# Source one-hots by eight compares with a number per partition in place of one compare of two tensors

## The chip, the cores and the metric

The kernel runs on one core of a Trainium2 chip. The metric is the device time of one launch in microseconds. The time before is a median of three runs.

## The reference

A graph of 3125 nodes and 100,000 edges, sorted by destination, goes through four layers, each with a layer norm and a ReLU in front and added to its input. The change touches only the first, a graph filter. For each node it needs the number of edges that arrive and, three times over, a sum over edges:

```python
deg = segment_sum(ones_like(dst), dst)
d_invsqrt = power(clip(deg, 1.0, None), -0.5)[:, None]
h = THETA[0] * feat
for k in range(1, len(THETA)):
    agg = segment_sum((feat * d_invsqrt)[src], dst)
    feat = feat - agg * d_invsqrt
    h = h + THETA[k] * feat
```

The kernel does not gather for this. It counts how many edges go from each source to each destination, as a matrix of 3200 by 3200 numbers, and then each sum over edges is a product of matrices. The other three layers (attention with eight heads, three relational convolutions with four edge types, and a last attention) come after it and are not touched.

## The kernel before

The program is a row of blocks; all engines meet at the end of each. The block `sort_count_filter` ranks the edges by source (VectorE), sends each edge's record to its place in a list by source, in DRAM (GpSimd), counts the edges (VectorE, TensorE, ScalarE), and applies the filter (`filter_stages`: TensorE multiplies, VectorE adds up). The next block is the second layer; it reads the list by source.

**The sends.** `send_edges` (line 403) issues 784 indirect DMAs from GpSimd, each with one record of four numbers for each of 128 partitions, as soon as the places are known. GpSimd has nothing else to do in this block after its tables, and it ends its part with a wait for all of these DMAs.

**Counting.** The edges are taken in tiles of 128, a tile in 128 partitions. Destinations are cut into 25 windows of 128, and a window into 8 blocks of 16. A *visit* is a pair of a tile and a block of destinations that some of its edges reach. For a visit, two one-hot matrices are made with 128 rows, one for each edge: `hot_aj` (trace name `hot_block`, 128x400) marks at once the high part of the edge's source (25) and its destination within the block (16), and `hot_s` (`hot_low_src`, 128x128) marks the low part of its source. Their product on TensorE, 128x400, is added to one of eight PSUM banks, one for each block of the window. Keys for the first are in `key` (float32), the low parts of the sources in `low_src` (bf16), a column for each visit; both are made by `prepare`, once, ahead of counting.

**The order.** Visits go in half turns of `BATCH` = 8, and each of `HALVES` = 2 halves of the buffers takes one half turn, so VectorE can be up to two half turns ahead of TensorE. For a half turn, `one_hots` waits for `s_used`, makes eight `hot_aj` with one instruction each (line 1143), and then all eight `hot_s` with one instruction (line 1145), which raises `s_hot`. `sums` on TensorE waits for `s_hot`, does eight matmuls (line 1171) and raises `s_used`. At the end of a window, ScalarE copies the eight banks (line 1190), and TensorE begins the next window as banks come free. There are 142 half turns in this graph.

The two forms of compare on VectorE are these: `tensor_scalar` compares one tensor with one number for each partition, read from a column; `tensor_tensor` compares two tensors, here both read with a repeat, 8 numbers spread over 128 places and 128 places repeated 8 times.

**What follows in the block.** `degrees` on VectorE (lines 1042 to 1076) makes the degrees from tables, with runs of `tensor_scalar` (line 1055, 128x640) among its instructions. Then the filter: 3750 matmuls of line 2781, updates of lines 2729 and 2741 on VectorE, and beside them VectorE works for later layers (lines 1342, 1345 and 1529, for example).

Of the kernel before, what the change touches and what calls it, by code (L numbers as in the profile page):

```python
# [4 lines left out]
F32 = mybir.dt.float32  # L5
I32 = mybir.dt.int32
BF16 = mybir.dt.bfloat16
ALU = mybir.AluOpType
# [4 lines left out]
P = 128  # L13
# [41 lines left out]
class Chain:  # L55
# [3 lines left out]
    def __init__(self, engine, sem):  # L59
        self.engine, self.sem, self.n = engine, sem, 0  # L60
# [61 lines left out]
def bc(ap, shape):  # L122

    return ap.to_broadcast(shape)
# [714 lines left out]
BATCH = 8  # L839
HALVES = 2  # L840
TURN = BATCH * HALVES
VISITS = -(-(TE + BLOCKS + W * (TURN - 1)) // P) * P
# [3 lines left out]
class BlockCounts:  # L846
# [6 lines left out]
    def __init__(self, k, const, rows):  # L853
        self.k, self.rows = k, rows
        f16 = mybir.dt.float16
        C7 = TILE_COLS // P
        self.at_aj = k.sb(const, "block_iota", [P, W, J], f16)
        self.visit_no = k.sb(const, "visit_iota", [P, VISITS], f16)
        self.tile_at = k.sb(const, "tile_numbers", [P, C7])
        self.vals = k.sb(const, "tile_values", [P, 4, TILE_COLS], BF16)  # L860
        self.up = k.sb(const, "tiles_up", [P, 2, P], BF16)
        self.down = k.sb(const, "degrees_down", [P, 2, P])
        self.one16 = k.sb(const, "one_row", [1, P], BF16)
        self.last_f = k.sb(const, "tile_last", [P, C7])
        self.near_d = k.sb(const, "degree_iota", [P, self.DEG_PARTS * P], f16)
        self.level = k.sb(const, "level_starts", [P, 3])
        self.deg_level = k.sb(const, "degree_levels", [P, W])
        self.key = k.sb(const, "visit_key", [P, VISITS])
        self.low_src = k.sb(const, "visit_low_src", [P, VISITS], BF16)
        self.table = k.sb(const, "visit_banks", [1, VISITS // BATCH], I32)  # L870
        self.group_i = k.sb(const, "window_groups", [1, W + 1], I32)
        self.iota16 = k.sb(const, "count_iota", [P, P], BF16)
        self.zero = k.sb(const, "count_zero", [1, PSUM_BANK], BF16)
        self.full = k.sb(const, "full_tiles", [P, 2, 3])
        self.pick = k.sb(const, "first_tile_pick", [P, W + 1])
        with ExitStack() as prep:
            self.junk = k.sb(prep, "count_junk", [P, PSUM_BANK])
            self.win = k.sb(prep, "window_visits", [P, 4, W])
            self.win_i = k.sb(prep, "window_visits_i", [P, W], I32)
            self.col = k.sb(prep, "block_columns", [P, 2, 3])  # L880
            self.sel = k.sb(prep, "block_select", [P, W])
            self.first_of = k.sb(prep, "block_first_of_window", [P, 2])
            self.jump = k.sb(prep, "block_jumps", [P, 2, P], BF16)
            self.minus = k.sb(prep, "block_minus", [P, 2, P], BF16)
            self.place = k.sb(prep, "block_bank", [P, 2, P], BF16)
            self.past = k.sb(prep, "block_past", [P, 2, VISITS], BF16)
            self.tile = k.sb(prep, "visit_tile", [P, VISITS], f16)
            self.sel_tile = k.sb(prep, "visit_select", [P, C7, VISITS], BF16)
            self.vals_i = k.sb(prep, "tile_values_i", [P, TILE_COLS], I32)
            self.bank_f = k.sb(prep, "visit_bank", [1, VISITS])  # L890
            self.packed = k.sb(prep, "visit_packed_banks", [1, VISITS // BATCH])
        with ExitStack() as late:
            self.step_h = k.sb(late, "tile_steps_high", [P, C7, P], BF16)
            self.step_l = k.sb(late, "tile_steps_low", [P, C7, P + 1], BF16)
            self.last_b = k.sb(late, "tile_last_batch", [P, 2, C7])
            self.over = k.sb(late, "tiles_behind", [P, 2, C7, self.DEG_PARTS * P], BF16)
            self.inside = k.sb(late, "degree_inside", [P, W])
            self.upto = k.sb(late, "edges_up_to", [P, W])
            self.deg_junk = k.sb(late, "degree_junk", [P, PSUM_BANK])
        ring = ExitStack()  # L900
        self.hot_aj = k.sb(ring, "hot_block", [P, HALVES, BATCH, AJ], BF16)
        self.hot_s = k.sb(ring, "hot_low_src", [P, HALVES, BATCH, P], BF16)
        self.crow = k.sb(ring, "count_rows", [P, 2, W, P])
        ring.close()
        (self.s_io, self.s_cv, self.s_full, self.s_fsum, self.s_off, self.s_bank, self.s_sel, self.s_out, self.s_taken,
         self.s_up, self.s_steps, self.s_over, self.s_deg, self.s_in, self.s_upto, self.s_shift, self.s_hot, self.s_used,
         self.s_sum, self.s_row, self.s_z, self.s_dv) = (
            k.sem(f"count_{name}") for name in
            ("iotas", "v", "full_counted", "full_spread", "jumps_made", "past_made", "visits_selected", "prepared",
             "prepared_taken", "tiles_up", "steps_made", "behind_made", "degrees_summed", "degrees_inside", "upto_made",  # L910
             "degrees_shifted", "hot", "used", "window_summed", "row_copied", "zero_set", "degree_steps"))
        self.s_st = [k.sem(f"count_stored{q}") for q in range(2)]
        self.outs = [(what, c) for what in ("off", "key", "src", "bank") for c in range(len(self.CHUNKS))]
# [222 lines left out]
    def one_hots(self, v):  # L1136
        every = v.value_load(self.group_i[0:1, W:W + 1], min_val=1, max_val=VISITS // TURN)
        with v.Fori(0, every) as m:
            for h in range(HALVES):
                v.wait_ge(self.s_used, m * HALVES + (h + 1))  # L1140
                v.nop(nofuse=True)
                for n in range(BATCH):
                    v.tensor_scalar(self.hot_aj[:, h, n, :], self.at_aj[:, :, :].rearrange("p a j -> p (a j)"),  # L1143
                                    self.key[:, bass.ds(m * TURN + (h * BATCH + n), 1)], None, ALU.is_equal)
                v.tensor_tensor(self.hot_s[:, h, :, :],  # L1145
                                bc(self.low_src[:, bass.ds(m * TURN + h * BATCH, BATCH)].unsqueeze(2), [P, BATCH, P]),
                                bc(self.iota16[:, :].unsqueeze(1), [P, BATCH, P]), ALU.is_equal).then_inc(self.s_hot, 1)

    def sums(self, pe):
        k = self.k  # L1150
# [836 lines left out]
def edge_rows(k, tag, table_src, cols_src, by_dst, cols_dst, consume, finish, turned, run, spread=False, keep_rows=None,  # L1987
# [7 lines left out]
    with ExitStack() as ctx:  # L1995
# [49 lines left out]
        def vector(v):  # L2045
# [7 lines left out]
            for r in range(AHEAD):  # L2053
                v.wait_ge(s_loc[r], 16)
                one_hots(0, r)

            def group(n, r, i, par, pair):
                ahead = (r + AHEAD) % R
                v.wait_ge(s_mm, n + 1)
                v.wait_ge(s_loc[ahead], (i + (1 if r == 0 else 2)) * 16)  # L2060
                v.nop(nofuse=True)
                one_hots(i, ahead)
                if pair is not None:
                    pairs.one_hots(v, *pair[0:3])
                v.wait_ge(s_mm, n + 2)
                v.wait_ge(s_row[r], (i + 1) * (16 * G))
                v.nop(nofuse=True)
                consume(v, n, r, par, a[:, r, :, :], by_place[:, r % 2, :, 0:cols_dst]).then_inc(s_done, 1)
                if r == R - 1 and finish is not None:
                    v.wait_ge(s_done, n + (R + 1))  # L2070
                    v.nop(nofuse=True)
                    finish(v, i, par)
                if r == 2:
                    turned.scan(v, i)
                    run.sums(v, i, par)
                if r == 3:
                    run.drops(v, i)
# [1294 lines left out]
```

## Time and profile before

| | |
|---|---|
| median of 3 runs | 5626.16 us (5621.98 to 5627.52) |
| the profiled execution's own time | 5610.39 us |
| its span | 5608.6 us |
| mean granted clock of TensorE | 0.817 of full speed |
| busy: TensorE, VectorE, GpSimd, ScalarE | 71%, 57%, 61%, 15% of the span |
| line 1143, block compares | 1136 instructions, 294.9 us busy |
| line 1145, compares of two tensors | 142 instructions, 171.7 us busy |
| line 403, sends | 784 instructions, 995.9 us busy |

Times in the rows are from the start of the span. PE is TensorE, DVE is VectorE, ACT is ScalarE and POOL is GpSimd. Busy time is a sum over instructions; VectorE begins an instruction while the one before it drains, so the length of one is more than the distance from one to the next.

### The profile page before, as it was taken

To read this page: it belongs to the slowest core of one execution; us is meant where nothing else is said; L and a number is where in the kernel's file an instruction comes from. 1 tells how busy PE (TensorE), PEld (TensorE's weight loads), DVE (VectorE), ACT (ScalarE), POOL (GpSimd) and SP (SyncE) were. 2 spreads that over 40 slices of the span, in tenths; PEclk is the share of its full clock that TensorE was granted. 3 is DMA by queue.
4 is the path that set the end of the run, shared out by engine and by line. 5 is a ranking of instruction groups with operands and counts; after the bars stand their busy time and mean duration, and the time that the engine had idled before them with its cause. 6 is when DMAs were issued, how large, how long until landed. Compare 5 with 4: busy or idle time off the path is not lost. (4 is left out here: it accounts for less than half of the span.)

```text
span 5608.6 us, 86030 instructions
## 1 busy us (share of the span) xinstructions
PE 3960.0 (71%) x18026; PEld 2663.9 (47%) x18027; DVE 3177.9 (57%) x8308; ACT 860.6 (15%) x2517; POOL 3407.5 (61%) x3301
## 2 busy tenths in 40 slices
PE   6976777999238788787566598988998644444443
PEld 5852223999224444444355354455454344434432
DVE  6989876986046666666677522222222455555555
ACT  2210112100012222222100100100100022222221
POOL 0048887887747777777200077477477277777773
PEclk9999887999668988898699799999999855555555
DMA  4311234777138787878355477777777633333332
GB/s 128 99 57 36 71 95 132 264 249 252 48 82 225 216 224 215 221 217 224 98 146 156 150 261 255 255 258 248 262 255 246 179 88 87 88 88 88 87 88 56
DMA packets 564877, 911.02 MB, mean 162 GB/s; under 512 B 100563, under 2 KB 402664, under 8 KB 526004
## 3 DMA queue, kind: packets, MB, share of 16 engines
q1 hardware_dynamic: 459630, 742.44, 41.8%
q0 software_dynamic: 105024, 166.00, 12.8%
q8 instruction: 92, 1.51, 0.1%
q14 instruction: 131, 1.07, 0.1%
HBM read 677.34 MB, written 230.78 MB: 162 GB/s over the span
## 5 line engine op out<-in xcount | busy, mean ns | idle before, releaser
L403 POOL DMA_INDIRECT by_src<-src_rec,src_pos x784 | 995.9, 1270 | 528.9 <-DVEq L315 290.2
L3031 POOL DMA_INDIRECT l_gathered<-l_table,l_st x816 | 774.1, 949 | 822.0 <-issue 810.7
L2041 POOL DMA_INDIRECT l_edges_by_src<-l_q,src_i x816 | 780.6, 957 | 341.1 <-issue 228.9
L2041 POOL DMA_INDIRECT l_edges_by_src<-l_by_src,src_i x816 | 789.7, 968 | 300.9 <-issue 219.2
L3100 PE MATMUL psum<-l_blocks,l_rows 128*128 128x512 f32 (+1 forms) x2016 | 836.8, 564 | 2.3 <-ACT l_rows L3042 2.3
L2135 PE MATMUL psum<-l_rows,l_edges_hot_t 128*128 x1632 | 443.0, 452 | 548.1 <-DVE l_scores L3171 521.6
L1939 PE MATMUL psum<-pair_hot_weight,pair_hot_dst 128*128 128x512 f32 x1200 | 645.6, 680 | 174.4 <-DVE pair_hot_dst L1929 166.3
L3059 DVE TENSOR_SCALAR l_hot<-iota,l_loc,l_weight 128x128 f32<-128x128 f32 x816 | 230.5, 360 | 850.6 <-PE psum L3111 798.2
L2135 PEld LDWEIGHTS psum<-l_rows,l_edges_hot_t 128*128 128x128 f32 x1632 | 378.7, 329 | 620.7 <-issue 620.6
L3100 PEld LDWEIGHTS psum<-l_blocks,l_rows 128*128 128x128 f32 x2016 | 364.1, 198 | 359.0 <-issue 354.2
L1939 PEld LDWEIGHTS psum<-pair_hot_weight,pair_hot_dst 128*128 128x128 f32 x1200 | 239.5, 215 | 421.4 <-issue 417.7
L2781 PE MATMUL psum<-l_scaled,l_counts 128*128 128x128 f32 x3750 | 424.8, 277 | 1.9 <-ACT l_scaled L2705 1.9
L2781 PEld LDWEIGHTS psum<-l_scaled,l_counts 128*128 128x128 f32 x3750 | 424.1, 194 | 2.0 <-issue 2.0
L1171 PE MATMUL psum<-hot_block,hot_low_src 128*128 128x400 bf16 x1136 | 291.6, 390 | 146.0 <-DVE hot_low_src L1145 109.1
L1143 DVE TENSOR_SCALAR hot_block<-block_iota,visit_key 128x400 bf16<-128x400 f16 x1136 | 294.9, 327 | 96.6 <-PE psum L1171 95.4
L1927 DVE TENSOR_SCALAR pair_hot_weight<-pair_iota,pair_staged 128x512 f32<-128x512 f32 x600 | 336.0, 560 | 8.6 <-PE psum L1939 8.2
L1636 PE MATMUL psum<-l_sum_rows,l_sum_hot 128*128 128x128 f32 x1632 | 247.4, 300 | 123.8 <-issue 113.8
L3111 PEld LDWEIGHTS psum<-l_hot,l_gathered 128*128 128x128 f32 x1632 | 219.9, 201 | 220.5 <-issue 219.8
L3111 PE MATMUL psum<-l_hot,l_gathered 128*128 128x128 f32 x1632 | 237.1, 292 | 122.4 <-issue 122.3
L3157 DVE TENSOR_TENSOR l_edges_by_src<-l_edges_by_src,psum 128x512 f32<-128x512 f32 x204 | 140.2, 687 | 286.2 <-DMA l_edges_by_src<-l_q,src_i 220.2
L2135 PEld LDWEIGHTS psum<-l_dst_rows,l_edges_hot_t 128*128 128x128 f32 x1632 | 218.1, 197 | 160.6 <-issue 159.8
L1636 PEld LDWEIGHTS psum<-l_sum_rows,l_sum_hot 128*128 128x128 f32 x1632 | 211.8, 203 | 160.7 <-issue 160.5
(561 smaller groups left out, 5183.1 us busy)
## 6 DMA issues: line engine op xcount, KB each, us to landing
l_blocks<-pair_blocks SPq DMA_DIRECT2D x216, 1024.0 KB, 5.3
l_counts<-counts SPq DMA_DIRECT2D x67, 1600.0 KB
pair_blocks<-pair_block SPq DMA_DIRECT2D x75, 1024.0 KB, 5.9
l_edges_loc<-loc_by_tile SPq DMA_DIRECT2D x416, 128.0 KB, 3.3
l_rows<-l_edges_by_src SPq DMA_DIRECT2D x204, 256.0 KB
l_sum_rows<-l_rows SPq DMA_DIRECT2D x204, 256.0 KB, 2.6
counts<-count_rows SPq DMA_DIRECT2D x25, 1600.0 KB, 7.5
attr_space<-in_edge_attr SPq DMA_DIRECT2D x14, 1568.0 KB
```

Source lines behind the costliest of these rows:

```text
L403: pool.indirect_dma_start(table, bass.IndirectOffsetOnAxis(ap=pos[:, e:e + 1], axis=0), rec[:, e, :], None).then_inc(s_out[g % R], 16)
L1143: v.tensor_scalar(self.hot_aj[:, h, n, :], self.at_aj[:, :, :].rearrange("p a j -> p (a j)"), self.key[:, bass.ds(m * TURN + (h * BATCH + ...
L1171: ins = pe.matmul(k.psum[:, bass.ds(bank * PSUM_BANK, AJ)], self.hot_s[:, h, n, :], self.hot_aj[:, h, n, :], start=False, stop=False)
L1636: ins = pe.matmul(k.psum[:, bass.ds(to[g] * D, D)], hot[:, r, g, :], rows[:, r, g, :], start=False, stop=False)
L1927: v.tensor_scalar(self.hot_w[:, place, :], self.wide[:, :], self.near[:, q, j, 1:2], self.near[:, q, j, 2:3], ALU.is_equal, ALU.mult).then ...
L1939: pe.matmul(self.bank(b), self.hot_d[:, place, :], self.hot_w[:, place, :], start=j == self.first[b], stop=j + 1 == self.first[b + 1]).the ...
L2041: pool.indirect_dma_start(a[:, r, g, :], None, table_src, bass.IndirectOffsetOnAxis(ap=k.src_i[:, n * G + g:n * G + g + 1], axis=0))\
L2135: ins = pe.matmul(by_place[:, q, g, 0:cols_dst], hot_t[:, r, g, :], by_dst[:, bass.ds(of[g], 1), :].rearrange("p a c -> p (a c)"), start=T ...
L2781: ins = pe.matmul(k.psum[:, to * D:(to + 1) * D], cnt[:, u, to * P:(to + 1) * P], scaled[:, r % 2, w, :], start=n == 0 and to == bank[0], ...
L3031: pool.indirect_dma_start(sent[:, p, g, :], None, by_type, bass.IndirectOffsetOnAxis(ap=st[:, p, g:g + 1], axis=0))\
L3100: ins = pe.matmul(k.ps[c][:, 0:n * P].rearrange("p (a s) -> p a s", s=P), rows[:, b, t * D:(t + 1) * D], blocks[:, 0:n, t, :], start=b == ...
L3111: ins = pe.matmul(k.psum[:, bass.ds(to[g] * P, P)], sent[:, p, g, :], hot[:, p, g, :], start=False, stop=False)
```

## The change

The one instruction with two tensors is replaced by eight `tensor_scalar`, one for each visit of the half turn; the last of them raises `s_hot`. For this the low parts of the sources stand in float32, like the keys. To make room, the visit numbers (`visit_no`, used in `prepare` before the low parts are written) lie in the memory of `low_src`, and the bank numbers (`bank_f`, written at the end of `prepare`) in that of `sel_tile`, which is not read any more by then.

```diff
-        self.visit_no = k.sb(const, "visit_iota", [P, VISITS], f16)
+        self.low_src = k.sb(const, "visit_low_src", [P, VISITS])
+        self.visit_no = self.low_src[:, :].bitcast(f16)[:, 0:VISITS]
...
-        self.low_src = k.sb(const, "visit_low_src", [P, VISITS], BF16)
...
-            self.bank_f = k.sb(prep, "visit_bank", [1, VISITS])
+            self.bank_f = self.sel_tile[0:1, 0:2, :].rearrange("p c v -> p (c v)").bitcast(F32)
...
-                v.tensor_tensor(self.hot_s[:, h, :, :],
-                                bc(self.low_src[:, bass.ds(m * TURN + h * BATCH, BATCH)].unsqueeze(2), [P, BATCH, P]),
-                                bc(self.iota16[:, :].unsqueeze(1), [P, BATCH, P]), ALU.is_equal).then_inc(self.s_hot, 1)
+                for n in range(BATCH):
+                    ins = v.tensor_scalar(self.hot_s[:, h, n, :], self.iota16[:, :],
+                                          self.low_src[:, bass.ds(m * TURN + (h * BATCH + n), 1)], None, ALU.is_equal)
+                ins.then_inc(self.s_hot, 1)
```

## Rows read from the trace of the kernel before

**Rows 1.** The head of the profile's page.
```profile
span 5608.6 us, 86030 instructions
```
**Rows 2.** Waits, 405 to 953 us: total us, times, longest us.
```profile
DVE hot_block L1143 <- PE psum L1171: 95.4, 25, 4.2
```
**Rows 3.** Timeline, middle of a window: start us, us, instruction, count.
```profile
607.89 1.94 DVE L1143 TENSOR_SCALAR hot_block<-block_iota,visit_key 128x400 bf16<-128x400 f16 x8
...
609.76 1.21 DVE L1145 TENSOR_TENSOR hot_low_src<-visit_low_src,count_iota 128x1024 bf16<-128x1024 bf16 x1
...
610.89 1.94 DVE L1143 TENSOR_SCALAR hot_block<-block_iota,visit_key 128x400 bf16<-128x400 f16 x8
...
611.29 1.81 PE L1171 MATMUL psum<-hot_block,hot_low_src 128*128 128x400 bf16 x8 [1.23 <-DVE hot_low_src L1145]
```
**Rows 4.** Line 1145 by stretches: from:to, length, busy (count), clock, DMA share, GB/s.
```profile
405.00:485.00 80.00, 27.73 (x23) 0.95 0.05 9
485.00:953.00 468.00, 142.77 (x118) 0.85 0.33 84
```
**Rows 5.** Timeline, the end of the block on VectorE and GpSimd.
```profile
1441.63 0.29 DVE L2741 SCALAR_TENSOR_TENSOR x_sb<-l_h,x_sb 128x128 f32<-128x128 f32 x1
...
1576.27 0.96 POOL L403 DMA_INDIRECT by_src<-src_rec,src_pos  x1 [0.30 <-issue]
...
1593.90 4.93 DVE L153 BATCH_NORM_STATS2 ln_stat<-x_sb 128x6 f32<-128x128 f32 x25 [151.98 <-PEq L96]
```
**Rows 6.** Timeline, GpSimd in the same window and behind it.
```profile
604.97 1.06 POOL L403 DMA_INDIRECT by_src<-src_rec,src_pos  x1 [0.30 <-issue]
...
607.73 2.23 POOL L403 DMA_INDIRECT by_src<-src_rec,src_pos  x1 [0.30 <-issue]
...
610.26 2.70 POOL L403 DMA_INDIRECT by_src<-src_rec,src_pos  x1 [0.30 <-issue]
...
621.12 0.96 POOL L403 DMA_INDIRECT by_src<-src_rec,src_pos  x1 [0.30 <-issue]
```
**Rows 7.** Line 403 by stretches; columns as in rows 4.
```profile
405.00:485.00 80.00, 65.37 (x49) 0.95 0.05 9
485.00:953.00 468.00, 386.92 (x267) 0.85 0.33 84
953.00:1160.00 207.00, 166.75 (x133) 0.95 0.69 235
1160.00:1441.60 281.60, 225.82 (x184) 0.98 0.75 257
1441.60:1577.30 135.70, 103.00 (x108) 0.50 0.03 2
```
**Rows 8.** Timeline, the start of the next window on VectorE and GpSimd.
```profile
624.17 2.31 DVE L1143 TENSOR_SCALAR hot_block<-block_iota,visit_key 128x400 bf16<-128x400 f16 x8 [4.20 <-PE psum L1171]
...
624.91 1.05 POOL L403 DMA_INDIRECT by_src<-src_rec,src_pos  x1 [0.30 <-issue]
...
626.40 1.21 DVE L1145 TENSOR_TENSOR hot_low_src<-visit_low_src,count_iota 128x1024 bf16<-128x1024 bf16 x1
```
**Rows 9.** Timeline, a run of compares behind counting on VectorE, and GpSimd.
```profile
984.46 2.31 DVE L1055 TENSOR_SCALAR tiles_behind<-degree_iota,tile_last_batch 128x640 bf16<-128x640 f16 x7
...
985.10 0.96 POOL L403 DMA_INDIRECT by_src<-src_rec,src_pos  x1 [0.30 <-issue]
...
986.69 0.34 DVE L1063 TENSOR_SCALAR_CACHE_REDUCE degree_junk<-psum,degree_levels 128x128 f32<-128x128 f32 x1
```
**Rows 10.** Timeline, one long VectorE instruction and the send beside it.
```profile
1004.31 3.49 DVE L2755 SCALAR_TENSOR_TENSOR x_sb<-l_h,x_sb 128x3200 f32<-128x3200 f32 x1
...
1005.42 3.21 POOL L403 DMA_INDIRECT by_src<-src_rec,src_pos  x1 [0.30 <-issue]
```
**Rows 11.** Line 1529: min/median/max ns of one, and a piece of the timeline.
```profile
L1529 DVE SCALAR_TENSOR_TENSOR conservation<-cons_hidden,cons_wc,conservation x256: 229/233/274, 1296.0 to 1336.3; 128x25 f32<-128x25 f32 x128
...
1299.78 3.38 DVE L1529 SCALAR_TENSOR_TENSOR conservation<-cons_hidden,cons_wc,conservation 128x25 f32<-128x25 f32 x21
```

## The prediction

> **What bounds the kernel now.** I read the list of waits in the counting stage first, then a timeline of some half turns, then the end of the block in which counting stands, and then the same stretch from GpSimd's side. The whole span is 5608.6 us [rows 1]; the profiled execution took 5610.39 us and the median of the runs is 5626.16 us, so I work out a difference in the profiled execution and take it off the median.
>
> In counting VectorE waits for TensorE only 95.4 us, in 25 places, once a window, for a free half [rows 2]. The timeline shows the rest. In the middle of a window VectorE is never idle: eight block compares take 609.76 - 607.89 = 1.87 us, which is 0.234 us each, and the compare of two tensors 610.89 - 609.76 = 1.13 us. So a half turn is 3.00 us, and TensorE needs 1.81 us of it [rows 3]. Read alone, this says that counting is bound by VectorE and that 142 half turns pass on what the compare costs: 24 with the one begun just ahead of 405 us, nearly all of them in the first and fullest window, and 118 in the other 24 windows, 4.9 in each [rows 4]. Of these some two a window are made ahead, inside the wait at a window's end.
>
> The end of the block says something else. VectorE does its last work of the filter, which follows counting in the same block, at 1441.63 + 0.29 = 1441.9 us, and its next instruction, of the next block, comes at 1593.90 after 151.98 us of idleness. In between, only GpSimd works: its last indirect send of edges begins at 1576.27 [rows 5]. So the end of the block is set by the 784 sends of line 403, not by counting. Counting and the filter could end about 135 us later at no cost; and the block ends earlier only if the sends do.
>
> How fast the sends go depends on VectorE. An undisturbed send takes 0.96 us and the next starts after 0.30 us more, 1.26 us (the one at 621.12) [rows 6]. In counting, 405 to 953 us, there are 49 + 267 = 316 of them [rows 7], one per 1.73 us: 548 - 316 x 1.26 = 150 us are lost there. This is what the change can move.
>
> **How sends and compares disturb each other.** In [rows 6] the send at 604.97 begins within a run of block compares (one half turn ahead of the run at 607.89, so from 604.89) and takes 1.06 us. The ones that begin while the compare of two tensors runs (before 607.89, and 609.76 to 610.89 [rows 3]) take 2.23 and 2.70 us. The first of them begins at 607.73 and ends at 609.96, 0.20 us after the next compare of two tensors has begun; the second, 610.26 + 2.70 = 612.96, ends as long after the place of the one behind, 609.76 + 3.00. From there the two engines stay locked in step: one send per half turn of 3.00 us. A run that begins after VectorE was idle does not do this: the run at 624.17 finds the send of 624.91 done in 1.05 us, and the run itself takes 626.40 - 624.17 = 2.23 us in place of 1.87, since VectorE gives way too [rows 8]. A run of seven compares with a number per partition, 640 wide, with no compare of two tensors ahead, lets a send through in 0.96 us [rows 9]. So I blame the slow sends on the turn from the two-tensor compare to the run of block compares, which the change removes: afterwards all 16 instructions of a half turn are compares with a number per partition.
>
> At this place the Trainium skill speaks against the change (SBUF — State Buffer, section "Who interferes with whom", and the part on the wrong intuition of a bandwidth pool): the port pair that VectorE and GpSimd share is an exclusive lock, a VectorE instruction in a two-port mode holds it for its full length, and GpSimd, which must write the descriptors of its own DMAs, waits until VectorE ends. The 3.21 us send under one 3.49 us instruction agrees [rows 10]; by that rule the lock goes with each instruction, and the trace has both outcomes when instructions follow one another. That rule read at its hardest is the slower rival below.
>
> **The change part by part.** Removed per half turn: 1.13 us of VectorE [rows 3]. Added: eight compares of 128 elements, which the trace does not show in this form. Above, each costs no more than the 400-wide one, 0.234 us. Below, it costs no less than the fixed part: 21 instructions of 25 elements take 3.38 us, (3.38 - 0.23) / 20 = 0.157 us apart, with 0.23 us the length of one [rows 11]; at one element a cycle their data are 0.026 us, which leaves 0.131 us. The 400-wide one then has 0.234 - 0.131 = 0.103 us for 400 elements, so 128 take 0.033 us and the compare 0.164 us. Eight are 1.31 us (bounds 1.05 and 1.87): undisturbed, a half turn goes from 3.00 to 3.18 us. That is slower, not faster, for VectorE. Another price is in the Trainium skill (VectorE: DVE Perf Modes, the section on the trn2 errata): 58 cycles plus a quarter cycle per element, an estimate of 0.094 us, with which the half turn would fall to 2.62 us and counting would end some 27 us earlier, so that the sends alone set the end and the time would be about 5513 us; its 0.165 us for 400 elements is not what the trace has (0.234), so the row decides.
>
> VectorE also gives way to sends. In [rows 8] 0.36 us went into one run with two sends at hand, in the run at 607.89 none [rows 3]; I take 0.13 us per send, and 2.3 sends per half turn: 0.3 us, so 3.5 us (3.2 without stalls, 3.7 with 0.2 us for each of 2.6). The first 24 half turns take some 80 / 24 = 3.33 us now [rows 4] and gain 4 us. Of the others 24 x 2.9 = 70 are not covered by the wait at the window's end, which is 4.20 us long [rows 8] against about 1 us more for two half turns made ahead: 70 x 0.5 = 35 us. Counting ends about 38 us later (bounds 7 and 57).
>
> The other edits move nothing in time: the source numbers stand in float32 in place of bf16 (the copy out of PSUM has the same elements), the visit numbers use their memory before they are written, and the bank numbers use memory of a table that is done. They run before 405 us, ahead of GpSimd's long stretch; cover or not, they cost no instruction more. The added instructions carry no DMA, no wait; the semaphore moves to the eighth compare.
>
> **The sum.** Sends in counting: one per 1.35 us (1.36 within runs, 1.26 at windows' ends), so (548 + 38) / 1.35 = 434 in place of 316. After counting 133 + 184 + 108 = 425 are left now; then 425 - (434 - 316) = 307. At the rates now, the first 133 take 207 us and the next 174 of 184 take 281.6 x 174 / 184 = 266 us [rows 7]: the last send ends at 953 + 38 + 473 = 1464 us. Now it ends at 1577.2, and the next block starts 16.7 us behind it [rows 5], which gives 1481. The filter then ends at 1441.9 + 38 = 1480, with a tail that the trace hides behind the sends: between 0 and the same 16.7 us, I take 8. The next block starts at 1488 in place of 1593.9: 106 us earlier, and all behind it moves as a whole. 5626 - 106 = 5520 us. The limit has then passed from GpSimd to TensorE and VectorE. With counting 7 us later and sends at 1.30 us the gain is about 128 us (5498); with sends at 1.50 us it is about 60 us (5566).
>
> **Rivals.**
> 1. *Starved sends, slower.* A send that waits is never let in between compares that follow one another without a gap; today the two-tensor compare is the gap (2.23 and 2.70 us, the second ended by it [rows 6]). Then sends go only while VectorE waits, some four in each window's 4.2 us and about 1.5 in its run: 5.5 x 24 + 3 = 135 in counting, 181 fewer than now. At 1.26 us each that is 228 us, and 16 us of longer counting: 5626 + 244 = 5870 us. For it: the 2.70 us rows. Against it: the sends that begin within a run, at 1.05 and 1.06 us [rows 6, 8], and [rows 9]. It decides from one send per 1.69 us on: that is where 586 us hold 346 sends, which just pays for the 38 us.
> 2. *Part of it.* Some sends still lock in step; one per 1.50 to 1.66 us gives 15 to 60 us: 5566 to 5611.
> 3. *No change.* The slow step has another cause than the two-tensor compare, sends stay at 1.7 us, and counting's extra hides in the 135 us before the end of the sends: 5620 to 5637.
> 4. *Counting as the bound*, the plain reading: 70 x 0.18 us, 13 us slower (5639). The 151.98 us of idleness [rows 5] speak against it; I count it into the third and first.
>
> **Chances.** Forecast (5498 to 5566) 0.60; part of it 0.09; no change within 0.2%, 11 us, about what measurement can tell, 0.06; slower 0.25, about half of it below 5690. So faster 0.69, same 0.06, slower 0.25. The likeliest case's range is 5498 to 5566; for 8 in 10 it must reach into the slower one: 5495 to 5690.
>
> **What would show it.** Right: sends in counting near 1.05 us with none of 2.70; more than 400 of them between 405 us and counting's end; compares of 128 elements 0.16 us apart, half turns of 3.2 to 3.7 us; the idleness of VectorE before the next block falling from 152 us to under 30. Wrong: sends longer than 3 us across whole windows, or the last send still near 1577 us.

## The result, and the profile after

The changed kernel is a little slower: 5663.16 us median of 20 runs (5625.94 to 5694.04) against 5626.38 us for the kernel before (20 runs, 5617.43 to 5643.93), a ratio of 1.0063 with a 95% interval of 1.0048 to 1.0079. That is 36.8 us, where 106 us less had been forecast. The time lies inside the range, but only because that was drawn out to 5690 for the first rival's sake; it moved that rival's way.

First the head of the page, and the lines of VectorE and GpSimd in the middle of a window, which answer to [rows 3, 6]. L1146 is the new compare.

```profile
span 5660.3 us, 88016 instructions
...
605.05 1.94 DVE L1143 TENSOR_SCALAR hot_block<-block_iota,visit_key 128x400 bf16<-128x400 f16 x8
605.35 2.52 POOL L403 DMA_INDIRECT by_src<-src_rec,src_pos  x1 [0.30 <-issue]
...
606.92 1.38 DVE L1146 TENSOR_SCALAR hot_low_src<-count_iota,visit_low_src 128x128 bf16<-128x128 bf16 x8
608.17 2.86 POOL L403 DMA_INDIRECT by_src<-src_rec,src_pos  x1 [0.30 <-issue]
608.22 1.94 DVE L1143 TENSOR_SCALAR hot_block<-block_iota,visit_key 128x400 bf16<-128x400 f16 x8
...
610.09 1.38 DVE L1146 TENSOR_SCALAR hot_low_src<-count_iota,visit_low_src 128x128 bf16<-128x128 bf16 x8
611.33 2.87 POOL L403 DMA_INDIRECT by_src<-src_rec,src_pos  x1 [0.30 <-issue]
```

VectorE does what the sum said: eight 128-wide compares take 608.22 - 606.92 = 1.30 us, which is 0.163 us each, and a half turn 3.17 us. The sends do not. The one at 608.17 begins just ahead of a run of eight 400-wide compares, waits through the run and ends at 611.03, 0.94 us after the first 128-wide compare (610.09). The one at 605.35 begins within a run and ends at 607.87, 0.95 us after the 128-wide compare of 606.92. After that the two engines are locked until the window's end: one send per half turn, now of 3.17 us instead of 3.00.

Next the sends by stretches, which answer to [rows 7] (from:to, length, busy (count), clock, DMA share, GB/s).

```profile
405.00:485.00 80.00, 70.25 (x33) 0.91 0.07 17
485.00:953.00 468.00, 391.54 (x252) 0.85 0.31 81
```

From 405 to 953 us there are 33 + 252 = 285 sends instead of 316. Counted over counting itself, from its first compare to its last matmul: 287 begin in 552.5 us, where 313 began in 548.2 us before. Of the 287, 106 take over 2 us and lose 185 us against 0.96 us each; before it was 64 with 102 us, and 55 between 1.2 and 2 us with 38 us, a class that is now empty. With the shorter ones, 189.5 us are lost in counting, and 151.7 us were. So two things moved: the long holds cost 83 us more, and the class between, which is looked at below, gave 38 us back. Behind counting it is 92.3 against 90.2 us.

Last the end of the block, which answers to [rows 5].

```profile
1444.41 0.29 DVE L2742 SCALAR_TENSOR_TENSOR x_sb<-l_h,x_sb 128x128 f32<-128x128 f32 x1
...
1616.06 0.96 POOL L403 DMA_INDIRECT by_src<-src_rec,src_pos  x1 [0.30 <-issue]
...
1633.68 4.93 DVE L153 BATCH_NORM_STATS2 ln_stat<-x_sb 128x6 f32<-128x128 f32 x25 [188.98 <-PEq L96]
```

The filter ends 2.8 us later than before, but the last send and the next block come 39.8 us later. The account, from the sends' own lengths: 189.5 - 151.7 = 37.8 us more lost in counting and 92.3 - 90.2 = 2.1 us more behind it, 39.9 us together. The profiled execution is 51.7 us longer than that of before; the other 12 us lie in later blocks. The medians differ by 36.8 us only, and the profiled execution of the kernel before (5610.39 us) was faster than all of its 20 runs.

### The profile page after: what moved, and what is told of

It is laid out like the page before. It is cut to its first block and busy times, and to the rows that moved or that the text cites. A ratio compares the mean times of both kernels' runs of the same rounds, so it can differ in the third digit from the quotient of the medians.

```text
span 5660.3 us, 88016 instructions
## 1 busy us (share of the span) xinstructions
PE 3944.6 (70%) x18024; PEld 2653.2 (47%) x18027; DVE 3191.6 (56%) x9302; ACT 860.9 (15%) x2517; POOL 3454.0 (61%) x3301
## 5 line engine op out<-in xcount | busy, mean ns | idle before, releaser
L403 POOL DMA_INDIRECT by_src<-src_rec,src_pos x784 | 1035.5, 1321 | 529.1 <-DVEq L315 290.6
L1143 DVE TENSOR_SCALAR hot_block<-block_iota,visit_key 128x400 bf16<-128x400 f16 x1136 | 281.5, 317 | 88.6 <-PE psum L1172 87.2
L2052 DVE TENSOR_SCALAR l_edges_hot_t<-l_edges_loc,pid 128x512 f32<-128x512 bf16 x414 | 204.9, 495 | 143.0 <-issue 88.8
```

The lines of the kernel that those rows point to most:

```text
L403: pool.indirect_dma_start(table, bass.IndirectOffsetOnAxis(ap=pos[:, e:e + 1], axis=0), rec[:, e, :], None).then_inc(s_out[g % R], 16)
```

## Experiments

After the result the prediction's own theory, that the turn from the two-tensor compare makes sends slow, stood against this one, the *run theory*: a send waits as long as VectorE goes through wide compares without a stop, and gets in at a stop or among the short 128-wide compares. The twelve kernels ran in three groups of four, each group on another chip and beside runs of the kernel before. Its medians there (5653.45, 5680.64 and 5664.45 us, against 5626.38 us above) differ by more than the change is worth, so the ratios within a group are what is compared; the changed kernel itself was timed in the first comparison alone, and ratios of different groups are held against each other with that doubt. In all fourteen traces what follows this block takes 4012 to 4027 us, so the start of the next block can be compared between traces.

**Shorter runs in the changed kernel.** First the two kinds of compare alternate, one 400-wide, one 128-wide, eight times:

```diff
                     v.tensor_scalar(self.hot_aj[:, h, n, :], ...)
-                for n in range(BATCH):
                     ins = v.tensor_scalar(self.hot_s[:, h, n, :], ...)
```

> The changed kernel with the sixteen compares of a half turn in turns: one of 400 elements, then one of 128, eight times. Run theory (a send that meets the 400-wide compares early in a run of them is held until the run ends and goes on at the first 128-wide one): no send is held longer than about 0.25 us, sends take 0.96 to 1.3 us, more than 400 of them fall into counting, and the time is 5500 to 5545 us. Rival, gapless-stream theory (a stream of number-per-partition compares without a gap lets in one send per half turn, whatever the order): one send per 3.2 us in full windows and 5650 to 5680 us, as the changed kernel.

Measured: 5515.04 us, ratio 0.9749 (0.9722 to 0.9776). Two pieces of its timeline, a window of counting and a place behind it:

```profile
604.89 0.31 DVE L1143 TENSOR_SCALAR hot_block<-block_iota,visit_key 128x400 bf16<-128x400 f16 x1
605.05 0.98 POOL L403 DMA_INDIRECT by_src<-src_rec,src_pos  x1 [0.30 <-issue]
605.12 0.24 DVE L1145 TENSOR_SCALAR hot_low_src<-count_iota,visit_low_src 128x128 bf16<-128x128 bf16 x1
...
1234.38 1.05 DVE L1403 SCALAR_TENSOR_TENSOR visit_window<-visit_number,visit_starts,visit_window 128x816 f32<-128x816 f32 x1
1235.03 21.65 POOL L403 DMA_INDIRECT by_src<-src_rec,src_pos  x1 [0.30 <-issue]
1235.36 1.05 DVE L1406 SCALAR_TENSOR_TENSOR win_src<-visit_number,start_src,win_src 128x816 f32<-128x816 f32 x1
1236.34 1.98 DVE L1412 COPY_PREDICATED visit_nodes<-visit_past,edge_tiles 128x801 f32<-128x801 int32 x2
```

The same 16 instructions, in another order, let 402 sends begin in counting, none over 1.29 us. The second piece is a hold many times as long: a send of 21.65 us, and behind it one of 22.57 us, while VectorE goes from one wide instruction to the next without a stop. The first of the two ends at 1256.68 us in the middle of that stream, though, which stops only at 1278.72, and four sends just ahead of it take 1.24 to 4.09 us in the same stream. So a stream without a stop can hold a send for long, and now and then one gets in.

Then four of each kind, twice (`for q in range(0, BATCH, 4)` around both loops):

> The changed kernel with runs of four 400-wide and four 128-wide compares in turn. Run theory: a send is held at most 4 x 0.234 = 0.94 us, so it takes at most about 1.9 us and there is at least one per half of a half turn (1.6 us); 340 to 400 sends in counting; 5540 to 5620 us. Gapless-stream theory: one send per half turn, 5650 to 5680 us.

Measured: 5566.33 us, ratio 0.9839 (0.9809 to 0.9869), 366 sends in counting, the held ones at most 1.78 us. Half the run is less than half the wait (0.82 against 1.91 us beyond the undisturbed 0.96); the ratio lies between that of one and of eight.

**What the compares cost alone.** In both kernels the sends are held until counting is done:

```diff
         pool.wait_ge(s_pos, 1)
+        pool.wait_ge(counts.s_row, (W + 1) * PER_WINDOW)
         send_edges(pool, s_sent, rec, pos, k.list_src)
```

> The kernel before, with GpSimd's sends held back until all counts are copied, so that counting runs undisturbed. Send theory (the end of the block is that of the sends): all 784 sends come after counting; half turns of 3.00 us in the first window too, counting about 535 to 545 us long; the block ends some 450 us later, about 6050 to 6100 us. Rival, counting theory (the compares themselves set the time): counting as before, and only as much later as sends cannot hide behind the filter, under 5800 us.

> The changed kernel with the same hold. Send theory: the only difference to the held kernel before is what the eight compares cost VectorE by themselves, 0.17 us in each half turn that the window's wait does not cover, so counting is 12 to 18 us longer and so is the whole time; the +37 us of the unheld kernels is not to be seen. Counting theory: the held kernels differ by about 37 us, as the unheld ones do.

Measured: 6060.33 us and 6073.69 us, with runs of either within 18 us. The difference, 13.4 us, is what the change costs VectorE by itself (counting in the traces: 532.5 against 546.9 us, 14.4 us). In the real kernels this cost is hidden behind the sends.

**The kernel before with shorter runs.** Four block compares and one two-tensor compare for four visits, twice. That doubles the turns which the prediction blamed.

```diff
+                for q in range(0, BATCH, 4):
+                    for n in range(q, q + 4):
+                        v.tensor_scalar(self.hot_aj[:, h, n, :], ...)
+                    ins = v.tensor_tensor(self.hot_s[:, h, q:q + 4, :], ...)
+                ins.then_inc(self.s_hot, 1)
```

> The kernel before with its half turn cut in two: four 400-wide compares, one two-tensor compare for four visits, and again. Run theory (the run of 400-wide compares holds the send): a send is held for at most four of them, takes at most about 1.9 us, and the time is 5540 to 5620 us on the scale of 5626 us for the kernel before. Theory of the prediction (the turn from the two-tensor compare to the block compares holds the send): there are now two such turns in a half turn, so sends are held as often or more: 5620 to 5680 us.

Measured: 5559.35 us, ratio 0.98 (0.9717 to 0.9882), a larger gain than expected (5514 us on the scale of 5626). Its timeline, in the fastest of four runs:

```profile
605.09 0.68 DVE L1146 TENSOR_TENSOR hot_low_src<-visit_low_src,count_iota 128x512 bf16<-128x512 bf16 x1
605.60 1.23 POOL L403 DMA_INDIRECT by_src<-src_rec,src_pos  x1 [0.30 <-issue]
605.70 1.01 DVE L1144 TENSOR_SCALAR hot_block<-block_iota,visit_key 128x400 bf16<-128x400 f16 x4
...
606.63 0.68 DVE L1146 TENSOR_TENSOR hot_low_src<-visit_low_src,count_iota 128x512 bf16<-128x512 bf16 x1
```

The send begins in the two-tensor compare, as the slow ones of [rows 6] did, waits through the run of four and ends at 606.83, 0.20 us after the next two-tensor compare has begun. No send in its counting takes more than 1.45 us, where 64 took over 2 us. Twice the turns, and the kernel is faster: the number of turns does not set how long a send is held, the length of the run does. That no such turn is needed, the changed kernel shows, which has none and holds 106 sends for over 2 us.

**A stop in the run.** The changed kernel, with VectorE waiting for its own fourth block compare:

```diff
+                    if n == 3:
+                        ins.then_inc(self.s_gap, 1)
+                        v.wait_ge(self.s_gap, m * HALVES + (h + 1))
+                        v.nop(nofuse=True)
```

> The changed kernel with one stop in each run: after the fourth 400-wide compare VectorE waits for that compare's own end. Run theory: any stop of the stream lets the held send in, so a send is held for at most four compares; the stop costs 0.2 to 0.4 us per half turn; 5540 to 5640 us (before: 5626). Rival (only a narrow compare lets a send in, not a stop): one send per half turn, which is now 3.4 us, 5680 us or more.

Measured: 5520.7 us, ratio 0.9704 (0.963 to 0.978), again more than expected. Its timeline in counting and at the end of the block:

```profile
604.65 1.01 DVE L1144 TENSOR_SCALAR hot_block<-block_iota,visit_key 128x400 bf16<-128x400 f16 x4
605.12 0.95 POOL L403 DMA_INDIRECT by_src<-src_rec,src_pos  x1 [0.30 <-issue]
...
605.86 1.04 DVE L1144 TENSOR_SCALAR hot_block<-block_iota,visit_key 128x400 bf16<-128x400 f16 x4 [0.20 <-DVE hot_block L1144]
606.38 0.96 POOL L403 DMA_INDIRECT by_src<-src_rec,src_pos  x1 [0.31 <-issue]
...
1461.89 0.96 POOL L403 DMA_INDIRECT by_src<-src_rec,src_pos  x1 [0.30 <-issue]
...
1488.86 0.29 DVE L2747 SCALAR_TENSOR_TENSOR x_sb<-l_h,x_sb 128x128 f32<-128x128 f32 x1
...
1497.06 4.93 DVE L153 BATCH_NORM_STATS2 ln_stat<-x_sb 128x6 f32<-128x128 f32 x25 [7.91 <-PEq L96]
```

An idle time of 0.20 us in each half turn makes counting 42 us longer than in the changed kernel (594.7 us) and the kernel 3% faster than the one before: 441 sends begin in counting, none over 1.77 us. It is the idle time that does it: every half turn of every kernel here begins with a wait and a `nop` as well, and where that wait is already met and VectorE does not idle, sends are held all the same. The end of the block is now set by the filter, 7.91 us ahead of the next block, and no longer by the sends.

**Two other causes for the hold.** Was it the rhythm, a half turn of a length at which each send meets a run? Or the form, 16-bit compares at 0.234 us? The first is tried with 448-wide compares (a longer half turn; TensorE reads the first 400 columns), the second with the block numbers in float32 (0.337 us apart, a half turn of 4.00 us). For the room, both move `idle` to memory that is given up after ranking.

```diff
-        self.at_aj = k.sb(const, "block_iota", [P, W, J], f16)
+        self.at_aj = k.sb(const, "block_iota", [P, W + 3, J], f16)
...
-        self.hot_aj = k.sb(ring, "hot_block", [P, HALVES, BATCH, AJ], BF16)
+        self.hot_aj = k.sb(ring, "hot_block", [P, HALVES, BATCH, AJ + 3 * J], BF16)
...
```

> The changed kernel with block compares of 448 elements instead of 400 (48 columns more, which TensorE does not read); compares 0.246 instead of 0.233 us apart. Run theory: the width does not matter, one send per half turn, which is 3.27 us: 5665 to 5695 us (before: 5626). Rhythm theory (a send is held only because the compares follow one another at a spacing that its tries always meet at the same point): at another spacing sends get in within the run, at 1.0 to 1.3 us, and the time is 5520 to 5600 us.

```diff
-        self.at_aj = k.sb(const, "block_iota", [P, W, J], f16)
+        self.at_aj = k.sb(const, "block_iota", [P, W, J])
```

> The changed kernel with the block iota in float32, so that the 400-wide compares read four bytes an element and are slower (an estimate from the 128-wide compare of line 1876 and others: about 0.34 us apart, a half turn 4.0 us, counting some 80 us longer). Fast-form theory (only the form with both sides of 16 bits holds sends): sends at 1.0 to 1.3 us, the filter's end sets the block's end: 5540 to 5600 us (before: 5626). Run theory without regard to the form: one send per 4.0 us in full windows: 5780 to 5900 us.

Measured: 5643.56 us, ratio 0.9956 (0.9918 to 0.9994), and 5658.93 us, ratio 0.9946 (0.9903 to 0.9988). The 448-wide kernel:

```profile
616.57 2.96 POOL L403 DMA_INDIRECT by_src<-src_rec,src_pos  x1 [0.30 <-issue]
616.62 2.05 DVE L1143 TENSOR_SCALAR hot_block<-block_iota,visit_key 128x448 bf16<-128x448 f16 x8
...
618.59 1.38 DVE L1146 TENSOR_SCALAR hot_low_src<-count_iota,visit_low_src 128x128 bf16<-128x128 bf16 x8
```

The float32 kernel, in one window and in the next:

```profile
604.72 3.70 POOL L403 DMA_INDIRECT by_src<-src_rec,src_pos  x1 [0.30 <-issue]
604.78 2.78 DVE L1143 TENSOR_SCALAR hot_block<-block_iota,visit_key 128x400 bf16<-128x400 f32 x8
...
607.48 1.38 DVE L1146 TENSOR_SCALAR hot_low_src<-count_iota,visit_low_src 128x128 bf16<-128x128 bf16 x8
...
624.65 2.78 DVE L1143 TENSOR_SCALAR hot_block<-block_iota,visit_key 128x400 bf16<-128x400 f32 x8
625.12 2.47 POOL L403 DMA_INDIRECT by_src<-src_rec,src_pos  x1 [0.30 <-issue]
...
627.35 1.53 DVE L1146 TENSOR_SCALAR hot_low_src<-count_iota,visit_low_src 128x128 bf16<-128x128 bf16 x8
627.89 0.96 POOL L403 DMA_INDIRECT by_src<-src_rec,src_pos  x1 [0.30 <-issue]
```

Held sends again: 2.96 us with the wider run, and 3.70 us with the longer one, which ends at 608.42, 0.94 us after the first 128-wide compare of 607.48. So neither this spacing nor this form is needed for the hold. The times fit less well. The 448-wide kernel's ratio is 5602 us on the scale of 5626, below the run theory's 5665 to 5695 and at the upper edge of the rhythm theory's 5520 to 5600; 95 sends of over 2 us stand in its counting, and the next block comes at 1623.92 us, between that of the kernel before and of the changed one. So a part of the moment at which a send tries is not excluded. The time expected of the float32 kernel was too high, and the last four lines show why. In some 65 of its 142 half turns two sends begin, one of them held: mostly one that begins 0.47 us into the run and takes 2.47 us, and one of 0.96 us among the 128-wide compares. So 363 sends begin in its counting, which itself takes 650.6 us; the longer counting pays for itself in sends, and its last send begins at 1617.9, as in the changed kernel (1616.1).

**Where in the run a send begins.** In the changed kernel's trace most held sends begin near the start of a run, and nine that begin 0.47 us into one, with no idle time ahead of it, take 0.96 us. So the place could be what decides. Two kernels, with 110 of the sends issued one per half turn; the second releases them from the second 400-wide compare instead of the seventh 128-wide one:

```diff
         for e in range(g * SEND, (g + 1) * SEND):
+            if phase is not None and 60 <= e < 170:
+                pool.wait_ge(phase, e - 60 + 14)
+                pool.nop(nofuse=True)
...
                     ins = v.tensor_scalar(self.hot_s[:, h, n, :], ...)
+                    if n == BATCH - 2:
+                        ins.then_inc(self.s_phase, 1)
```

> The changed kernel in which 110 of the sends (60 to 169) are issued one per half turn, each released by the seventh 128-wide compare, so that it begins within about 0.1 us of the start of the next run of eight 400-wide compares. Both theories: sends of 2.7 to 2.9 us in the middle of windows, one per 3.17 us. About 110 sends fewer go into counting, so the time is about 5780 to 5820 us.

> As the run with sends placed at the start of the run, but each is released by the second 400-wide compare and so begins 0.5 to 0.7 us into the run. Place theory (a send is held only if it begins from 0.5 us ahead of a run to 0.3 us behind its start): sends near 1.0 us, and the run longer than 1.87 us by 0.2 to 0.4 us. Rival (any send begun in a run that has no stop is held to its end, and the short ones in the traces stood in runs that were disturbed already): it ends 0.94 us behind the first 128-wide compare, 2.2 to 2.4 us. The time is about 5780 to 5820 us by both.

Measured: 5795.19 and 5789.66 us, one run each, as expected of both. The release came some 0.7 us later than I had counted on, so the sends stand 0.68 and 1.30 us into the run, still two places inside it. The first kernel:

```profile
592.77 1.96 DVE L1147 TENSOR_SCALAR hot_block<-block_iota,visit_key 128x400 bf16<-128x400 f16 x8
593.45 2.13 POOL L406 DMA_INDIRECT by_src<-src_rec,src_pos  x1 [1.04 <-DVE hot_low_src L1150]
...
594.63 1.39 DVE L1150 TENSOR_SCALAR hot_low_src<-count_iota,visit_low_src 128x128 bf16<-128x128 bf16 x8
```

The second, in the middle of a window and at the start of the next:

```profile
593.25 1.95 DVE L1147 TENSOR_SCALAR hot_block<-block_iota,visit_key 128x400 bf16<-128x400 f16 x8
...
594.55 1.50 POOL L406 DMA_INDIRECT by_src<-src_rec,src_pos  x1 [1.66 <-DVE hot_block L1147]
...
595.11 1.39 DVE L1152 TENSOR_SCALAR hot_low_src<-count_iota,visit_low_src 128x128 bf16<-128x128 bf16 x8
...
600.33 1.96 DVE L1147 TENSOR_SCALAR hot_block<-block_iota,visit_key 128x400 bf16<-128x400 f16 x8 [3.83 <-PE psum L1178]
...
601.64 1.01 POOL L406 DMA_INDIRECT by_src<-src_rec,src_pos  x1 [5.58 <-DVE hot_block L1147]
602.20 1.39 DVE L1152 TENSOR_SCALAR hot_low_src<-count_iota,visit_low_src 128x128 bf16<-128x128 bf16 x8
```

Both are held: the sends end at 595.58 and 596.05, 0.95 and 0.94 us after the first 128-wide compare. The place theory falls; why the nine at 0.47 us got in stays open. The last three lines show what counts besides: a send at the same place, 1.31 us into a run, takes 1.01 us where the run follows an idle time of 3.83 us. In this trace that holds for all 18 sends begun some 1.3 us into a run behind an idle time, and all 88 begun there in a run without one take 1.5 us.

**The stop without the change.** The same wait as above, put into the kernel before:

> The kernel before, with a stop of VectorE behind the fourth block compare and nothing of the change. Run theory: the stop alone does what it did in the changed kernel; sends 0.95 to 1.3 us, one per 1.35 to 1.45 us in counting, next block at 1490 to 1505 us in place of 1593.9, ratio to before 0.970 to 0.980. If the eight 128-wide compares had a part in that gain, sends stay over 1.5 us apart and the ratio is 0.985 to 1.0.

Measured: 5590.69 us, ratio 0.9876 (0.984 to 0.9912), less gain than expected of the stop alone, and in the lower part of what was expected if the 128-wide compares have a part. Its timeline:

```profile
596.08 1.21 DVE L1150 TENSOR_TENSOR hot_low_src<-visit_low_src,count_iota 128x1024 bf16<-128x1024 bf16 x1
596.18 1.95 POOL L403 DMA_INDIRECT by_src<-src_rec,src_pos  x1 [0.30 <-issue]
597.22 1.20 DVE L1144 TENSOR_SCALAR hot_block<-block_iota,visit_key 128x400 bf16<-128x400 f16 x4
...
598.43 0.96 POOL L403 DMA_INDIRECT by_src<-src_rec,src_pos  x1 [0.30 <-issue]
```

Two sends per half turn of 3.52 us, of 1.95 and 0.96 us; 356 begin in counting. The 1.95 us are not the run of four. In the kernel before, at a window's end, a send begun in a two-tensor compare is slow with nothing behind that compare but idle time:

```profile
514.84 1.21 DVE L1145 TENSOR_TENSOR hot_low_src<-visit_low_src,count_iota 128x1024 bf16<-128x1024 bf16 x1
...
515.34 1.54 POOL L403 DMA_INDIRECT by_src<-src_rec,src_pos  x1 [0.31 <-issue]
...
517.19 0.96 POOL L403 DMA_INDIRECT by_src<-src_rec,src_pos  x1 [0.30 <-issue]
```

It ends at 516.88, 0.83 us after the compare's end at 516.05. So do, within 0.02 us, all 55 sends of 1.2 to 2 us in the counting of the kernel before, 25 with idle time and 30 with a run behind the compare, and all 136 of this kernel with the stop, 24 of them with idle time behind. So the two-tensor compare holds a send by itself, whatever follows; the stop cannot help there, and the change takes that hold away. In the changed kernel with the stop the longest send takes 1.77 us, and 313 of 441 take under 1.0.

So the four corners are: before 1, the change 1.0063, the stop 0.9876, both 0.9704. They come from three groups, but the starts of the next block in the traces stand in the same order (1593.90, 1633.68, 1562.81 and 1497.06 us). The change is a loss by itself and a gain together with the stop.

**A version to beat the interleaved one.** The interleaved kernel with a wait for VectorE's own instruction ahead of line 1412, against the two long sends:

```diff
             v.wait_ge(s_past, b)
+            v.wait_ge(s_ws, b + 1)
             for f, s in ((0, s_src), (1, s_dst)):
```

> The interleaved kernel with one added wait for VectorE's own instruction two back, ahead of line 1412 behind counting. Run theory: the two sends of 21.65 and 22.57 us shrink to under 4 us, the sends behind counting lose some 25 to 41 us less, and the next block begins at 1480 to 1497 us in place of 1522.3: ratio to before 0.967 to 0.971, a little under 0.9749 of the interleaved one. If those two sends were held by something other than VectorE's stream without a stop, they stay and the ratio is 0.975.

Measured: 5518.54 us, ratio 0.9728 (0.9702 to 0.9755), not apart from the interleaved kernel's 0.9749. The two ranges overlap, and the expected ratio was missed. The trace shows the place mended (the sends from counting's end on, min/median/max in ns; then the next block):

```profile
L403 POOL DMA_INDIRECT by_src<-src_rec,src_pos x341: 954/959/3212, 959.6 to 1471.3; - x171
...
1488.90 4.93 DVE L153 BATCH_NORM_STATS2 ln_stat<-x_sb 128x6 f32<-128x128 f32 x25 [33.32 <-PEq L96]
```

No send is longer than 3.21 us, and the next block begins at 1488.90 instead of 1522.31 us. But the interleaved kernel's profiled execution took 5536.48 us and its three others 5512 to 5517 us, so the two long sends probably stood in that one alone; the others were not traced.

## Why the prediction was wrong

**What bounds the block: right.** The sends set its end. With the sends out of the way, the dearer compares show as 13.4 us; in the real kernels the end of the block followed the last send (+39.8 us both).

**The price of the compares: right.** 0.163 us measured against 0.164 worked out from line 1529's rows, and a half turn of 3.17 against 3.18 us undisturbed. The Trainium skill's price (VectorE: DVE Perf Modes, the section on the trn2 errata), an estimate of 0.094 us, is not what the trace has.

**The failed step** is this one: "So I blame the slow sends on the turn from the two-tensor compare to the run of block compares, which the change removes". The changed kernel has no such turn, and 106 of its sends in counting take over 2 us (185 us lost), where 64 did (102 us). What held those 64 was the run of eight behind the compare, which the change leaves in place: they end 0.20 us into the next two-tensor compare, and with twice the turns and runs of four there is none of them and the kernel gains 2% (5559.35 us). A smaller part of the blame was right: the two-tensor compare by itself holds the 55 sends of 1.2 to 2 us (38 us), and that the change does remove.

The evidence read for the turn was the sends at 1.05 and 1.06 us in a run. They were no exceptions: all 72 sends that begin in a run of the kernel before with no idle time ahead of it take 1.10 us at most. But this did not carry over to runs behind 128-wide compares: in the changed kernel 18 of 36 such sends are held, 2.5 us or longer. What makes the difference no run here shows, and it stays open, as does how the send in the 640-wide run of [rows 9] got in. The send of [rows 8] stood in a run that came straight after an idle time, and there a send passes wherever it begins (1.01 us, above).

**The sum behind it.** 434 sends in counting, one per 1.35 us, were forecast; 287, one per 1.925 us, were measured; next block at 1488, 1633.68 measured. In the kernel with the stop, where the sends do pass, the end comes out near the forecast: 441 begin in counting, the last at 1461.9 us (1464 forecast as its end), the filter ends 7.91 us ahead of the next block (8 taken), and that begins at 1497.06 us. Some of this is luck: counting is 594.7 us long there, not far from the 586 of the sum, because of 142 stops of 0.20 us that the sum does not have, and the 8 us were chosen between 0 and 16.7. Counting's 38 us more came out as 4.3. The term that was too large is the 0.13 us by which VectorE gives way to each send: against the kernels with held sends, counting is 15.6 us longer with 313 sends before, 5.6 us with 287 in the changed kernel and 14.5 us with 402 in the interleaved one, 0.05 us a send at most.

**The rivals.** The first named the mechanism, a send not let in between compares that follow without a gap, but mis-sized it (5870 us): it took the 128-wide compares for as closed as the 400-wide ones, and they let one send in per half turn. It said that the time turns at one send per 1.69 us; measured were 1.925 (changed kernel), 1.751 (before) and 1.522, 1.396 and 1.348 in the three faster versions of the changed kernel. The third rival was right that the slowest sends had another cause. At this place the Trainium skill (SBUF — State Buffer, the sections that the prediction names) had spoken against the change: a VectorE instruction in a two-port mode keeps GpSimd from writing descriptors until it ends. The trace agrees in direction (2.86 us) and goes further, since the wait goes on through eight instructions, or through a stream of them (21.65 us). The 3.49 us instruction of [rows 10], read as agreeing, reads two tensors, as the two-tensor compare does, and its send too ends 0.83 us after its end (1008.63 against 1007.80); in which mode an instruction runs, no trace here shows.

## What to carry to other kernels

When an engine that issues its own DMAs sets the end, look at how long VectorE goes without a stop, in a run of wide instructions or in one long instruction on two tensors, and not only at how busy it is: alternating wide and short compares, or one stop of 0.2 us per half turn, was worth 2.5 to 3% here, while the 13 us of VectorE that the change added by itself were hidden. A slow neighbour in a timeline is not yet the cause; before blaming the instruction in which a wait begins, look at what the wait ends with: here 55 sends ended 0.83 us after the two-tensor compare and 64 only with the run behind it.

## What the runs showed of the hardware that was not expected

- A send can wait across the borders between wide compares that follow without a stop: it was held for runs of eight (2.86 us at 400 wide, 2.96 at 448, 3.70 in float32), and for 21.65 us in a stream of 816-wide instructions. It gets in behind the run, although the 128-wide compares there follow one another without a stop as well, 0.163 us apart, and ends at one of two distances from the first of them: 88 of 106 in the changed kernel 0.94 to 0.96 us after it, the others 0.24 us; with float32, 90 of 106 at 0.23 to 0.24 us. It is not so always: in the kernel before no send that begins in such a run is held (72), and in the 816-wide stream some got in. What decides is not shown.
- A send that begins in a two-tensor compare ends no sooner than 0.83 us after the end of that compare, with idle time behind it as well (1.54 us, above).
- A run that follows an idle time lets sends in along its whole length, also one that begins 1.31 us into it (1.01 us); of the 84 that begin in such runs before and after the change, none takes over 1.10 us. A stop of 0.20 us in the middle of a window, with TensorE at work, is enough. What VectorE or GpSimd keeps from the stop on is not shown by any run here, and stays open.
